# Turns of the unit matrix in front of ten products of a decoder layer

## What was changed

Turns ahead of ten stages.

In front of ten stages named in WARM, TensorE turns the unit matrix (`ident`, 128x128) a number of times (the table gives a bank and a count of 6 to 18; 107 turns in all) into the first 128 columns of a bank. It first waits until that bank's earlier contents are drained. Nothing reads the result, no semaphore is counted up, and the bank's next real product starts afresh over it. The other engines have no function for the new stage.

```diff
--- before.py
+++ after.py
@@ -274,6 +274,30 @@
     return out
 
 
+WARM = {
+    ("rope", 0, 0, 0): (7, 10),
+    ("val", 0, 0): (4, 18),
+    ("amax", 0, 1, 0): (6, 6),
+    ("wqk", 0, 1, 0): (2, 12),
+    ("wqkt", 0, 0, 0): (2, 13),
+    ("wqk", 0, 2, 0): (2, 6),
+    ("wqk", 1, 2, 0): (3, 13),
+    ("wqkt", 1, 1, 0): (3, 13),
+    ("wqk", 1, 3, 0): (3, 6),
+    ("wqk", 0, 0, 0): (2, 10),
+}
+
+
+def warmed(stages):
+
+    out = []
+    for s in stages:
+        if s in WARM:
+            out.append(("warm",) + s)
+        out.append(s)
+    return out
+
+
 def all_stages():
     out = [("begin",), ("load_w", 0, 0), ("load_w", 0, 1), ("loads",), ("load_w", 0, 2), ("load_w", 0, 3), ("load_x", 1), ("split_w", 0, 0), ("split_w", 0, 1)] + head_stages() + list(LAST_HEADS) + window_first(0)
     out += window_stages(0, 8 * [([], [])] + [([("split_mlp", 0, k)], [("split_mlp_lo", 0, k)]) for k in range(14)])
@@ -333,6 +357,9 @@
                 use(s[:-1], int(next(banks)))
         elif kind in ("tr", "rope", "bias1", "val", "maxtr", "proj", "amax", "fold", "score"):
             use(s, int(next(banks)))
+        elif kind == "warm":
+            bank = WARM[s[1:]][0]
+            turns[s] = (bank, n[bank], fills[bank])
         elif kind == "wtr":
             for half in range(2 if a[2] == 0 else 0):
                 use(("wtr",) + a[:2] + (half,), (6 if a[1] else 0) + half)
@@ -386,7 +413,7 @@
     return out
 
 
-STAGES = all_stages()
+STAGES = warmed(all_stages())
 PLACES = places(STAGES)
 TURNS = bank_turns(STAGES)
 
@@ -925,6 +952,13 @@
                 bank = vacant(pe, "mup", L, b, c)
                 up_group(L, b, c if c < 5 else 10, bank).then_inc(fills("mup", L, b, c), 1)
 
+            def warm(*before):
+                bank, n, _ = TURNS[("warm",) + before]
+                if n:
+                    pe.wait_ge(sem[f"drained{bank}"], n)
+                for k in range(WARM[before][1]):
+                    pe.transpose(PS[:, bank, 0:P], ident[:], ident[:])
+
             def mpart(L, b, i):
                 if i == 0:
                     pe.wait_ge(sem["u_lo"], 5 * (NB * L + b) + 5)
@@ -942,7 +976,7 @@
                 m = pe.matmul(PS[:, bank, 0:D], UR[b % 2][:, 5, 0, i * P:(i + 1) * P], W2[:, 5, 1], start=False, stop=True)
                 m.then_inc(fills("mdown", L, b, i), 1)
 
-            does = dict(wvo=wvo, tr=tr, rope=rope, bias1=bias1, val=val, fold=fold, amax=amax, maxtr=maxtr, score=score, pv=pv, proj=proj, wtr=wtr, wqk=wqk, wval=wval, wqkt=wqkt, wscore=wscore, wpt=wpt, wpv=wpv,
+            does = dict(warm=warm, wvo=wvo, tr=tr, rope=rope, bias1=bias1, val=val, fold=fold, amax=amax, maxtr=maxtr, score=score, pv=pv, proj=proj, wtr=wtr, wqk=wqk, wval=wval, wqkt=wqkt, wscore=wscore, wpt=wpt, wpv=wpv,
                         wout=wout, mtr=mtr, mup=mup, mpart=mpart, mdown=mdown)
             for s in STAGES:
                 if s[0] in does:
```

## What the kernel has to compute

```python
def _L0_attn_ref(x, w_qkv, w_proj):
    qkv = x @ w_qkv
    qkv = qkv.reshape(B, N, 3, H, hd).transpose(2, 0, 3, 1, 4)
    q, k, v = (qkv[0], qkv[1], qkv[2])
    ...
    q = q * cos + _rotate_half(q) * sin
    k = k * cos + _rotate_half(k) * sin
    attn = jax.nn.softmax(jnp.einsum('bhqd,bhkd->bhqk', q, k) * scale, axis=-1)
    out = jnp.einsum('bhqk,bhkd->bhqd', attn, v)
    out = out.transpose(0, 2, 1, 3).reshape(B, N, D)
    return out @ w_proj

def _L0_xattn_ref(q, k, v, Wq, bq, Wk, bk, Wv, bv, Wo, bo):
    def proj(x, W, b):
        y = jnp.einsum('bsd,ed->bse', x, W) + b
        return y.reshape(B, S, H, dk).transpose(0, 2, 1, 3)
    Q, K, V = proj(q, Wq, bq), proj(k, Wk, bk), proj(v, Wv, bv)
    attn = jax.nn.softmax(jnp.einsum('bhqd,bhkd->bhqk', Q, K), axis=-1)
    out = jnp.einsum('bhqk,bhkd->bhqd', attn, V)
    out = out.transpose(0, 2, 1, 3).reshape(B, S, D)
    return jnp.einsum('bsd,ed->bse', out, Wo) + bo

def _layer(x, wqkv, qs, ksc, wo, lg, lb, w1, b1, w2, b2):
    h = shift_token(x)
    q, k, v = jnp.split(h @ wqkv, 3, axis=-1)
    q, k, v = (to_heads(q), to_heads(k), to_heads(v))
    q = l2norm(q) * qs
    k = l2norm(k) * ksc
    q, k = rotary_xpos(q, k)
    o = local_attention(q, k, v)          # windows of 128, the one before too
    x = x + o.transpose(0, 2, 1, 3).reshape(b, n, INNER) @ wo
    h = shift_token(x)
    h = (h - h.mean(-1)) / sqrt(h.var(-1) + 1e-05) * lg + lb
    a, g = jnp.split(h @ w1 + b1, 2, axis=-1)
    return x + (a * jax.nn.gelu(g, approximate=False)) @ w2 + b2

x = _layernorm(x + _L0_attn_ref(x, ...))
x = _layernorm(x + _L0_xattn_ref(x, ctx_1024, ctx_1024, ...))
x = _layernorm(x + _L0_ffn_ref(x, ...))      # two times _layer
```

## The kernel as it stood

| | |
|---|---|
| median of 3 runs | 2064.73 us (2061.18 to 2072.19) |
| profiled execution | 2069.69 us, span 2067.9 us |
| mean granted TensorE clock | 0.975 |
| TensorE (PE) busy | 1955.6 us, 95%, 19772 products |
| VectorE (DVE) busy | 1646.7 us, 80% |
| ScalarE (ACT) busy | 1536.3 us, 74% |
| GpSimd (POOL) busy | 1247.1 us, 60% |

### One profiled run, no edit

The page is one execution under the profiler, slowest core; times in us unless marked ns, Lnnn a source line. Parts: engine busy times, 40 slices in busy tenths (PEclk is TensorE's granted clock), DMA queues, the critical chain, the costliest instruction groups (busy, mean ns, idle before and its releaser), DMA issues. The chain is left out here.

```text
span 2067.9 us, 55494 instructions
## 1 busy us (share of the span) xinstructions
PE 1955.6 (95%) x19772; PEld 1414.9 (68%) x19772; DVE 1646.7 (80%) x3925; ACT 1536.3 (74%) x3610; POOL 1247.1 (60%) x1184
## 2 busy tenths in 40 slices
PE   5999999999999999869999998999789999999997
PEld 4445555455555554348888887888678888887887
DVE  7888888888888889459999995665379999985775
ACT  2688888888888888628999987454279998985443
POOL 3445566544445443667888775554368887765775
PEclk9999999999999999979999999999889999999999
DMA  4233333333333334301000001200100000001211
GB/s 139 84 112 117 117 107 117 122 117 117 118 118 129 129 131 138 113 32 56 13 2 3 2 13 30 69 16 1 44 2 8 8 3 3 17 8 47 74 49 46
DMA packets 90759, 132.90 MB, mean 64 GB/s; under 512 B 13888, under 2 KB 41280, under 8 KB 90496
## 3 DMA queue, kind: packets, MB, share of 16 engines
q1 hardware_dynamic: 87936, 120.97, 18.0%
q0 software_dynamic: 2560, 8.39, 1.1%
HBM read 47.14 MB, written 29.89 MB: 37 GB/s over the span
## 5 line engine op out<-in xcount | busy, mean ns | idle before, releaser
L1208 DVE TENSOR_REDUCE MX<-PS 128x1 f32<-128x512 f32 x1024 | 642.3, 683 | 96.6 <-PE PS L683 93.3
L1019 ACT ACTIVATE PT<-PS 128x512 f32<-128x512 f32 x1024 | 552.2, 614 | 93.0 <-PE PS L698 90.4
L698 PE MATMUL PS<-QS,KS 64*128 64x512 f32 x1024 | 365.9, 436 | 6.8 <-ACT PT L1019 5.0
L683 PE MATMUL PS<-KS,QS 64*128 64x512 f32 x1024 | 349.4, 432 | 6.6 <-DMA KS<-HL 2.4
L698 PEld LDWEIGHTS PS<-QS,KS 64*128 64x128 f32 x1024 | 164.2, 185 | 251.6 <-issue 216.1
L714 PE MATMUL PS<-PT,VP 128*17 128x512 f32 x2048 | 270.3, 600 | 3.8 <-ACT OT L1026 2.9
L1587 POOL TENSOR_TENSOR PB<-PB,RC 128x512 f32<-128x512 f32 (+1 forms) x192 | 182.1, 957 | 136.6 <-DVE RC L1337 136.6
L790 PE MATMUL PS<-WQ,XT 64*128 64x512 f32 x1536 | 225.1, 428 | 20.6 <-DVE RB L1291 7.4
L1083 ACT ACTIVATE PB<-PB,NMf 128x256 f32<-128x256 f32 (+1 forms) x512 | 242.0, 490 | 0.0
L1327 DVE CUSTOM_DVE_ANT_0 PB<-PS,mk,RN 128x256 f32<-128x256 f32 (+1 forms) x512 | 203.9, 445 | 2.4 <-PE PS L861 1.6
L683 PEld LDWEIGHTS PS<-KS,QS 64*128 64x128 f32 x1024 | 167.8, 186 | 50.1 <-issue 37.3
(11 more groups left out here) (196 smaller groups left out, 4628.6 us busy)
## 6 DMA issues: line engine op xcount, KB each, us to landing
od<-OT SPq DMA_DIRECT2D x64, 256.0 KB, 2.8
QS<-HL SPq DMA_DIRECT2D x96, 128.0 KB
KS<-HL SPq DMA_DIRECT2D x96, 128.0 KB
QS<-HL SPq DMA_DIRECT2D x48, 256.0 KB
KS<-HL SPq DMA_DIRECT2D x48, 256.0 KB
OC<-od SPq DMA_DIRECT2D x32, 256.0 KB
OC<-rs SPq DMA_DIRECT2D x32, 256.0 KB
X<-x SPq DMA_DIRECT2D x8, 512.0 KB, 4.7
```

Source lines behind the costliest of these rows:

```text
L683: pe.matmul(PS[:, bank, :], QS[rows, s, h // 2, qt * P:(qt + 1) * P], KS[rows, s, h // 2, :], start=True, stop=True).then_inc(fills("amax" ...
L698: pe.matmul(PS[:, bank, :], KS[rows, s, pair, kt * P:(kt + 1) * P], QS[rows, s, pair, :], start=True, stop=True).then_inc(fills("score", v ...
L1019: act.activation(PT[:, kt % 2, 2 * i + half], PS[:, TURNS["score", vb, g, kt, half, i][0], :], ACT.Exp).then_inc(drains("score", vb, g, kt ...
L1208: dve.tensor_reduce(MX[:, vb % 2, h // 8, qt, c:c + 1], PS[:, TURNS["amax", vb, h, qt][0], :], AX, ALU.max).then_inc(drains("amax", vb, h, ...
```

## Expected

TensorE bounds most of the span, but a serial chain across engines bounds the ten stages, where its clock falls. Clock gains summed to some 17 us, 60% counted, about 10 us: 2055 us predicted, range 2047 to 2064 us.

## Timing with the edit

Run time stayed within half a per cent, down by 0.26%.

The kernel took 2062.14 us (2053.49 to 2065.12, median of 20 runs) against 2066.44 us before (2060.86 to 2072.19, 20 runs): the ratio is 0.9974, 95% interval 0.9961 to 0.9986. The change gains about 4.3 us, 0.2%, a little under half of what was forecast. It lies in the part "within 0.5%".

What follows compares the result with a forecast made beforehand.

Steps and rivals of the forecast that it cites:

- within 0.5%: Whole kernel: the outcome of a time within 0.5% of before, given a chance of 0.50.
- serial chain: At the ten stages: a product, then VectorE, ScalarE and GpSimd, then the next product; TensorE idles and its clock drops.
- The price of 0.24 us for a turn: All turns: about 0.24 us each at the low clock, half at the full one; 6 to 13 cost 1.5 to 3.1 us cold.
- A delay of about 1 us: Second layer: 13 turns ahead of a wait of about 2 us hold the product up by about 1 us.
- The forecast's strongest way to no gain: Low clock outlasts the turns, which overrun waits by 1 to 2 us at four or five places; time 2069 us.
- The sum: Clock gains of all the stages with turns added up: some 17 us if all goes well.
- 60% of it: Share of the 17 us expected to come, about 10 us, as some products stay cold or gains end in VectorE waits.
- Rope: First batch's rotated queries and keys: about 2.5 us gained, by the same ratio of clocks.
- Val: First batch's value products: 1.2 us gained, from 2.93 us after idle time towards 1.72 us.
- Amax: First batch's scores whose maxima are sought: about 1 us gained.
- The first layer's three query-key products: Three wqk stages at the first layer: 2.3 to 2.6 us gained per stage, about 7.5 us together.
- The second layer's term: Second layer's wqk stages, one full and one half: about 4 us gained.

## Looking back

### Why the prediction was right in its mechanism and wrong in its size

**The measured outcome and its cause.** The change made the kernel 4.3 us faster (2062.14 against 2066.44 us, ratio 0.9974, interval 0.9961 to 0.9986) because some of the products behind waits came back hot, at TensorE's full clock, where they had been cold, at its lower one. It made it no faster than that because six of the ten groups of turns stop 1 to 6 us before the product, and the clock then falls in what is left of the wait, or soon after the product has begun. The numbers that show it: with the turns lengthened to about the waits, at the same ten places, the kernel took 2054.68 us against 2066.01 us, 11.3 us faster, and the products that the short turns had left cold ran hot: the first batch's val went from 2.93 to 1.70 us, the first layer's three query-key products from 4.83, 3.40 and 5.88 us to 3.41, 3.42 and 3.44 us. From the first transposes of the first layer's head to its fourth query-key product it took 40.3 to 41.2 us in the profiles of four kernels without turns there, 37.2 and 37.4 us with the short turns, and 33.6 and 34.5 us with the long ones.

**What bounds the kernel there: right.** The prediction said that these stages stand in a serial chain and that a hot product moves what follows. In the trace it does so in full: the second query-key product of the first layer took 2.5 us less, and the stage behind it started 3.69 us earlier where the product itself had started 1.20 us earlier. With the long turns the three query-key products and the transposes between them took 7.7 us less, and the head came to its end 7.4 us sooner.

**What the turns cost: right, and less.** The price of 0.24 us for a turn at the low clock and half of it at the full one held: ten took 2.34 us right at the start, 64 took 7.15 us, or 0.11 us each, and the 13 ahead of the second layer's third query-key product 2.96 us, or 0.23 us each, as the clock had fallen there. A delay of about 1 us was expected at the second layer, where 13 turns stand ahead of a wait of 2 us; it was 0.36 us, and 0.13 us at the next stage (its turns start at 1491.37 us; it begins 1.93 us behind the start of the transposes, against 1.80 us before). The forecast's strongest way to no gain, turns that overrun the waits and cost 1 to 2 us at four or five places, did not happen: they overran at the second layer alone, and by less than half a microsecond each.

**What the turns bring: the step that failed.** The sum took 17 us as the whole and 60% of it, 10 us, as what would come; 4.3 us came. The term that was mis-sized is the share of products that turn hot. Rope (the first batch's products for the rotated queries and keys): 2.5 us in the sum; its first ten products were still cold (0.63 us each), and it ended 0.5 us earlier. Val (its value products): 1.2 us in the sum; its first half stayed at 2.93 us and its second got slower, 2.87 against 1.72 us. Amax (the scores whose maxima are sought): 1 us in the sum; its first six products took 1.24 us before and 1.31 us after, so there was nothing to gain there. The first layer's three query-key products: 7.5 us in the sum; they gave 0.8, 2.5 and 0.1 us in the profiled execution, where the whole head got 3.8 us shorter. In a second profile, of a kernel with these four groups of turns alone, the head was 3.6 us shorter than before; that kernel gained 0.9 us by the medians (ratio 0.9990, 0.9976 to 1.0004). The second layer's term, about 4 us, was nearly right: the stretch with its turns took 19.8 us in three profiles with them, against 22.8 to 23.2 us in five without, some 3 us. Added up by place, the change brought 0.4 us up to the first layer (less than the profiles of kernels without turns in the first batch differ by there), 3.6 to 3.8 us at its head and some 3 us at the second's: an estimate of about 7 us from these traces, within the interval of the whole (2.9 to 8.1 us), and well under 17. The prediction named the reason for rope and val (the clock outlives the last product by some 4 us and then falls), but did not put it to the first layer, where products came back cold, or partly so, behind turns that had ended 1.19 and 2.02 us before. A wait of 2.0 us on its own already had a cold product behind it in the trace of before; that row could have told that the turns must reach up to the product.

**The draw of the profile.** The 17 us were read from one execution, at 2069.69 us one of the slower ones. For the two layers' heads that did no harm: the same products were cold in all the profiles of kernels without turns there (the first layer's three in four profiles, 16.7 to 17.7 us together; the second layer's third and fourth in five, 5.50 to 5.95 and 4.67 to 5.92 us). Whether they are in the fastest executions of the kernel before, which weren't profiled, isn't known. What the draw did inflate is the difference of the profiled pair, 12.3 us. Part of it stands at a place without turns: the second layer's second query-key product, with a wait of 3.38 us in both kernels, took 5.79 us in one profile and 3.40 us in the other. It took 3.41 us with the long turns at all ten places, too, and 4.63 to 5.89 us in the profiles of the five kernels with turns at one head alone, so chance and an indirect effect of the turns can't be told apart here. In 29 runs of the kernel before, those of 2071 us and more had a mean granted clock of 0.973 and those of 2061 to 2063 us one of 0.979. The kernels with turns go the same way: 2066 us at a mean of 0.975 before, 2062 us at 0.981 with the short turns, 2054.7 us at 0.986 with the long ones. The Trainium skill's page "TensorE: Matmul & The Clock Gate" (section "What's actually happening") says that the activity window by which this clock is set runs freely and isn't reset when a kernel starts, so that one kernel shows different numbers of cold products from run to run. The runs agree as far as they go: the 29 runs of one kernel, above, granted clocks of 0.973 to 0.979; how many products were cold in each wasn't measured.

**What stays open.** With the long turns in the first batch alone the kernel took 2066.68 against 2065.57 us (ratio 0.9993, 0.9980 to 1.0007), though val started 2.5 us earlier; with those at the first layer's head alone it took 2060.89 us (ratio 0.9986, 0.9971 to 1.0002). Together with the second layer's short turns, which gave 2.3 us alone, that doesn't come to 11.3 us by the medians. The traces do come to it: 2.5 to 2.7 us in the first batch, 6.5 and 7.4 us at the first layer's head and 3 us at the second's. But what such a gain is worth at the end of the kernel, where a shift also changes which later products the clock's steps meet, is known only as well as the intervals say. Nor was it tested whether turns must end close to the product or only be more: the long turns were both. The 2.4 us that the first batch's short turns gave by the medians have no counterpart in a trace, where only 0.4 us show.

### What to carry to other kernels

Work put into a wait to hold TensorE's clock should last about up to the product that it is for. Turns that stopped 1 to 6 us early gave 4 us here; turns that filled the waits gave 11 us, and cost next to nothing, since they ran in idle time. Size them by the clock that the trace shows at their place: a 128x128 float32 turn took 0.11 us where the clock was up, but 0.23 us at the second layer, where it had fallen, and there 13 of them held the product up by 0.36 us and still paid, with 2.2 us. And where an effect hangs on the clock, one profiled pair isn't evidence of its size: this one said 12.3 us for a change worth 4.3 us. The same stretch, measured in the profile of every variant, is evidence: here it set the gain of a head, 3.6 us, apart from a spread of 1 us.

### What the runs showed of the hardware

- A cold product doesn't need a long idle time right ahead of it. With six turns ending 1.19 us before it, the first layer's third query-key product took 5.88 us in one profile and 4.69 us in another, and 3.44 us when TensorE had been idle for 0.21 us in front of it and little before that. In the first of these the granted clock was 0.67 between 901 and 904 us, around the turns' end.
- The same turns don't fix when the clock falls. Between 23 and 29 us, in the wait ahead of the first batch's val, the granted clock was 0.94 in the changed kernel and 0.70 in the kernel with the same turns in the first batch alone, against 0.74 before. Val's first half took 2.93 us in all three, its second half 2.87, 2.93 and 1.72 us. The slower second half isn't a fixed cost of turns either: it took 2.93 us in the profile of a kernel with no turns in the first batch at all.
- The run's time follows the mean granted clock closely: in the kernel before, executions at 0.979 took about 2062 us and those at 0.973 about 2072 us.
